# Splitting the softmax finish from the PV step, copying some transposes on VectorE, and moving the weight loads of one FFN to another DMA queue

### What is the reference?

```python
x = x + L0_attn_a(layernorm(x))   # 16 heads, each block of 128 queries sees 384 keys
x = x + L0_ffn(layernorm(x))      # down(silu(gate(x)) * up(x)), hidden 3072
x = x + L0_attn_b(layernorm(x))   # local window (256 keys) plus 16 strided global keys
x = x + L0_ffn(layernorm(x))
x = x + L1_attn_a(layernorm(x))   # causal, up to 1152 keys per block, learned relative bias
x = x + L1_ffn(layernorm(x))      # w1/w2 gate, two hidden 4096x4096 layers, w3
x = x + L1_attn_b(layernorm(x))   # full attention, 2048 keys, position bias
x = x + L1_ffn(layernorm(x))
# attention: scores -> softmax -> attn @ v
```

### Which lines change?

Three edits. (1) In the layer-0 FFN the loads of gate, up and down weights are issued by SyncE in place of GpSimd. (2) In `emit_pv2`, which serves three of the four attentions (a, layer 0; a and b, layer 1), the copies of transposed groups alternate: even groups stay on ScalarE, odd groups go to VectorE. A group is up to four 128-wide chunks of keys. (3) In all four attentions `finish_softmax` of the pending block n-1 is emitted ahead of the scores of block n, and only its transposes and value products stay behind block n's exponential.

```diff
-    wd_done = dma(sp, c, "gpsimd", "wd",
+    wd_done = dma(sp, c, "sync", "fwd",
...
-            lg = dma(sp, c, "gpsimd", f"w{dbl}", [
+            lg = dma(sp, c, "sync", f"fw{dbl}", [
...
+            if gi % 2:
+                sev2 = c.S("ev")
+                sev2.n += 1
+                pt_done = ("ev", sev2.n)
+                c.pt_free[pb] = pt_done
+
+                def ptevac(v, pb=pb, tr_v=tr_v, slot=slot, sw=sw, gn=gn):
+                    v.wait_ge(smm.h, tr_v)
+                    wait(v, c, "mm", sw)
+                    v.tensor_copy(slot[:, 0:gn * 128],
+                                  c.pt[pb][:, 0:gn * 128]).then_inc(c.sem["ev"].h, 1)
+                sp.on("vector", ptevac)
+            else:
...
+                    a.copy(slot[:, 0:gn * 128],
+                           c.pt[pb][:, 0:gn * 128]).then_inc(sac.h, 1)
+                sp.on("scalar", ptevac)
...
-    def _l0a_flush(pend):
+    def _l0a_fin(pend):
+        blk, par, strips, kc_list = pend
+        pr = finish_softmax(sp, c, strips)
+        for h in (0, 1):
+            war[(blk, h, "recip")] = strips[h]["recip_done"]
+        return pr
+
+    def _l0a_pv(pend, p_ready):
...
             strips = []
+            pend_pr = _l0a_fin(pend) if pend is not None else None
             for h in (0, 1):
                 pbk = (nb * 2 + h) % 4
...
             if pend is not None:
-                _l0a_flush(pend)
+                _l0a_pv(pend, pend_pr)
```

More of the change, by code:

```diff
@@ L299, in mms @@
                     gf=gate_free, uf=up_free, lr=ln_ready):
-                te.wait_ge(c.sem[f"w{dbl}"].h, lg)
+                te.wait_ge(c.sem[f"fw{dbl}"].h, lg)
                 te.wait_ge(sev.h, lr)
@@ L365, in mmd @@
                     te.wait_ge(sev.h, hd)
-                    te.wait_ge(c.sem["wd"].h, wd)
+                    te.wait_ge(c.sem["fwd"].h, wd)
                     wait(te, c, bf[0], bf[1])
@@ L609, in emit_pv2, with ptevac @@
             sw = slot_war.get((h, (g0 // 4) % 2), 0)
[L610 to L620, removed]
+            if gi % 2:
[10 more added lines that the diff above has]
+            else:
+                sac = c.S("ac")
+                sac.n += 1
+                pt_done = ("ac", sac.n)
+                c.pt_free[pb] = pt_done
+                def ptevac(a, pb=pb, tr_v=tr_v, slot=slot, sw=sw, gn=gn):
+                    a.wait_ge(smm.h, tr_v)
+                    wait(a, c, "mm", sw)
+                    a.copy(slot[:, 0:gn * 128],
+                           c.pt[pb][:, 0:gn * 128]).then_inc(sac.h, 1)
+                sp.on("scalar", ptevac)
             pv_last = 0
@@ L719, in _l0a_flush @@
         nb = blk % TT
-        p_ready = finish_softmax(sp, c, strips)
-        for h in (0, 1):
-            war[(blk, h, "recip")] = strips[h]["recip_done"]
         pv_v = emit_pv2(sp, c, [p_str2[0][par], p_str2[1][par]], p_ready,
@@ L731, in _l0a_flush @@
                 pv_v)
+    def _l0a_flush(pend):
+        _l0a_pv(pend, _l0a_fin(pend))
     pend = None
@@ L913, in emit_attn_l0b, with _l0b_fin @@
     seq = 0
-    def _l0b_flush(pend):
+    def _l0b_fin(pend):
         blk, par, strips, stripsg, kc_list = pend
[L917 to L920, removed]
+        pr = finish_softmax(sp, c, strips)
+        prg = finish_softmax(sp, c, stripsg)
         for h in (0, 1):
@@ L923, in _l0b_flush, with _l0b_pv @@
             war[(blk, h, "grecip")] = stripsg[h]["recip_done"]
+        return (pr, prg)
+    def _l0b_pv(pend, prs):
+        blk, par, strips, stripsg, kc_list = pend
+        p_ready, pg_ready = prs
+        pp = blk // TT
+        nb = blk % TT
         pv_v = emit_pv_l0b(sp, c, [p_str2[0][par], p_str2[1][par]],
@@ L933, in _l0b_flush @@
                 pv_v)
+    def _l0b_flush(pend):
+        _l0b_pv(pend, _l0b_fin(pend))
     pend = None
@@ L1000, in emit_attn_l0b @@
             stripsg = []
+            pend_pr = _l0b_fin(pend) if pend is not None else None
             for h in (0, 1):
@@ L1052, in emit_attn_l0b @@
             if pend is not None:
-                _l0b_flush(pend)
+                _l0b_pv(pend, pend_pr)
             pend = (blk, par, strips, stripsg, list(range(lo // 128, hi // 128)))
@@ L1200, in emit_attn_l1b, with _l1b_fin, _l1b_pv @@
     seq = 0
-    def _l1b_flush_pv(pend, _st={}):
+    def _l1b_fin(pend):
+        blk, par, strips = pend
+        pr = finish_softmax(sp, c, strips)
+        for h in (0, 1):
+            war[(blk, h, "recip")] = strips[h]["recip_done"]
+        return pr
+    def _l1b_pv(pend, p_ready):
         blk, par, strips = pend
@@ L1216, in _l1b_flush_pv @@
                                p * S + nb * 128:p * S + (nb + 1) * 128], pv_v)
+    def _l1b_flush_pv(pend):
+        _l1b_pv(pend, _l1b_fin(pend))
     for p in range(8):
@@ L1267, in emit_attn_l1b @@
             strips = []
+            pend_pr = _l1b_fin(pend) if pend is not None else None
             seg_done = {0: 0, 1: 0}
@@ L1318, in emit_attn_l1b @@
             if pend is not None:
-                _l1b_flush_pv(pend)
+                _l1b_pv(pend, pend_pr)
             pend = (blk, par, strips)
@@ L1440, in emit_attn_l1a, with _l1a_fin, _l1a_pv @@
     eb = 0
-    def _l1a_flush(pend):
+    def _l1a_fin(pend):
+        blk, par, strips, kc_list = pend
+        pr = finish_softmax(sp, c, strips)
+        for h in (0, 1):
+            war[(blk, h, "recip")] = strips[h]["recip_done"]
+        return pr
+    def _l1a_pv(pend, p_ready):
         blk, par, strips, kc_list = pend
@@ L1457, in _l1a_flush @@
                 pv_v)
+    def _l1a_flush(pend):
+        _l1a_pv(pend, _l1a_fin(pend))
     pend = None
@@ L1575, in emit_attn_l1a @@
             strips = []
+            pend_pr = _l1a_fin(pend) if pend is not None else None
             for h in (0, 1):
@@ L1617, in emit_attn_l1a @@
             if pend is not None:
-                _l1a_flush(pend)
+                _l1a_pv(pend, pend_pr)
             pend = (blk, par, strips, list(range(p_start // 128, p_end // 128)))
```

### What does the profiler show before the change?

The page is one execution under the profiler, slowest core; times in us unless marked ns, Lnnn a source line. Parts: engine busy times, 40 slices in busy tenths (PEclk is TensorE's granted clock), DMA queues, the critical chain, the costliest instruction groups (busy, mean ns, idle before and its releaser), DMA issues.

```text
span 18626.5 us, 186800 instructions; the slowest of 8 cores (18428.5 to 18626.5 us)
## 1 busy us (share of the span) xinstructions
PE 11412.5 (61%) x51968; PEld 5326.6 (29%) x52584; DVE 4543.7 (24%) x10155; ACT 3475.3 (19%) x7070; POOL 468.8 (3%) x582
## 2 busy tenths in 40 slices
PE   3441067444774545459789795454545458898988
PEld 1220023222332222124343442222222223434434
DVE  2330022444224444430000003333333331000000
ACT  1330011221112222221001002333333321010000
POOL 0000021000210000000000000000000000000000
PEclk8555588556885555569999996555555557799878
DMA  4008943001333232336556561000000014565555
GB/s 69 5 2 103 119 122 95 7 4 50 112 82 109 97 109 95 109 111 141 125 131 138 126 132 44 6 6 6 6 6 6 5 40 113 116 138 126 128 113 118
DMA packets 3025904, 1476.32 MB, mean 79 GB/s; under 512 B 2729304, under 2 KB 2879064, under 8 KB 3021572
## 3 DMA queue, kind: packets, MB, share of 16 engines
q1 hardware_dynamic: 2901300, 1189.58, 25.5%
q0 software_dynamic: 123664, 274.74, 9.6%
HBM read 1422.13 MB, written 313.79 MB: 93 GB/s over the span
## 4 chain that ended last, share of the span: by engine, by line
PE 48%; DMA 14%; issue 12%; DVE 10%; ACT 9%; another core or an unknown queue 5%; DVEq 1%; ACTq 0%; SPq 0%; POOL 0%; POOLq 0%
PE ps L1818 17%; PE ps L635 6%; ACT arena_bf L618 5%; PE ps L420 5%; PE pt L603 5%; DMA arena_bf<-c_f1h 4%; ACT arena_bf L546 3%; PE ps L1861 3%; DMA arena_bf<-c_f1w 3%; PE ps L1754 2%; DMA e_scr<-arena_f 2%; DVE stat L534 2%; PE ps L1760 2%; DVE arena_f L519 2%
## 5 line engine op out<-in xcount | busy, mean ns | idle before, releaser
L1818 PE MATMUL ps<-arena_bf 128*128 128x512 bf16 x16056 | 3815.0, 398 | 175.8 <-DMA arena_bf<-c_f1h 95.8
L1818 PEld LDWEIGHTS ps<-arena_bf 128*128 128x128 bf16 x16384 | 1642.2, 101 | 2348.6 <-issue 1136.3
L635 PE MATMUL ps<-arena_bf 128*64 128x128 bf16 x6560 | 1149.3, 285 | 1665.9 <-ACT arena_bf L618 1665.5
L603 PE MATMUL pt<-c_ident,arena_bf 128*128 128x128 bf16 x6560 | 1004.1, 301 | 1852.3 <-DVEq L575 1805.9
L546 ACT ACTIVATE arena_bf<-arena_f,stat 128x256 bf16<-128x256 f32 (+6 forms) x1280 | 1129.0, 882 | 2830.0 <-DVE stat L534 2358.8
L635 PEld LDWEIGHTS ps<-arena_bf 128*64 128x64 bf16 x6560 | 828.7, 127 | 2121.7 <-issue 2100.3
L618 ACT COPY arena_bf<-pt 128x512 bf16<-128x512 bf16 (+3 forms) x1856 | 995.4, 536 | 2290.0 <-PE pt L603 2286.6
L1876 DVE SCALAR_TENSOR_TENSOR arena_f<-ps,arena_f 128x256 f32<-128x256 f32 x128 | 54.4, 425 | 4685.1 <-PE ps L1861 4685.1
L603 PEld LDWEIGHTS pt<-c_ident,arena_bf 128*128 128x128 bf16 x6560 | 560.2, 126 | 2165.5 <-issue 1995.6
L534 DVE TENSOR_REDUCE stat<-arena_f 128x1 f32<-128x256 f32 (+6 forms) x1280 | 1127.4, 889 | 108.5 <-DVE arena_f L519 3.7
L1302 DVE SCALAR_TENSOR_TENSOR arena_f<-ps,arena_bf 128x512 f32<-128x512 f32 x1024 | 624.8, 682 | 1993.5 <-PE ps L1283 1555.1
(11 more groups left out here) (125 smaller groups left out, 8283.4 us busy)
## 6 DMA issues: line engine op xcount, KB each, us to landing
arena_bf<-c_f1h SPq DMA_DIRECT2D x512, 1024.0 KB, 7.1
e_scr<-arena_f SPq DMA_DIRECT2D x256, 512.0 KB, 2.9
arena_bf<-c_f1w SPq DMA_DIRECT2D x512, 256.0 KB, 3.7
arena_f<-e_scr SPq DMA_DIRECT2D x128, 576.0 KB, 3.8
xbuf<-xa SPq DMA_DIRECT2D x128, 512.0 KB, 4.0
arena_bf<-c_f1w SPq DMA_DIRECT2D x32, 2048.0 KB, 9.1
arena_bf<-c_f0g POOLq DMA_DIRECT2D x192, 256.0 KB, 3.8
arena_bf<-c_f0u POOLq DMA_DIRECT2D x192, 256.0 KB, 4.0
```

The source lines that it names most:

```text
L603: te.transpose(c.pt[pb][:, u * 128:(u + 1) * 128], p[:, j * 128:(j + 1) * 128], c.ident[:, :]).then_inc(smm.h, 1)
L635: te.matmul(c.ps[a_banks[h]][64 * h:64 * h + 64, 0:qw], v_tm[:, kc * 1024 + 64 * hh: kc * 1024 + 64 * hh + 64], slot[:, u * qw:(u + 1) * q ...
L1818: ins = te.matmul(c.ps[pbk][:, :], hb[dbl][:, k * 128:(k + 1) * 128], src[:, k * 512:(k + 1) * 512], start=(k == 0), stop=(k == HB - 1))
```

### What were the times without the change?

| | before |
|---|---|
| median of 2 runs | 18840.17 us (18756.9 to 18923.43) |
| the profiled execution, its own time | 18628.04 us |
| its span on the slowest core | 18626.5 us |
| PE busy | 11412.5 us (61%) |
| DVE busy | 4543.7 us (24%) |
| ACT busy | 3475.3 us (19%) |
| POOL busy | 468.8 us (3%) |

### What did the forecast say?

The prediction took all four attentions as latency chains with no engine full. Its terms, -180 - 72 - 30 + 45 - 25 + 65 = -197 us, gave about 18640 us, range 18480 to 18830.

### What happened to the run time?

The edit saved 5.6% of the run time.

The changed kernel takes 17777.93 us (median of 11 runs, 17601.94 to 18140.96), the kernel before 18847.99 us (median of 10). The ratio is 0.9436, 95% interval 0.9376 to 0.9496: 5.6% faster, some 1060 us (950 to 1180 by the interval). Some executions are slow for any kernel, with one die at a lower granted clock, and the ratio compares only those that aren't.

A forecast was written before the change was run, and what follows sets the result against it.

The forecast's parts named there:

- Alternating the copies brings nothing: In the attentions' transposed-group copies: no gain from alternating engines, as TensorE still waits for each group's copy before the next transpose.
- nothing is gained: Early normalisation in attention b, layer 1: no gain at the first copy, as ScalarE runs from second exponential to copy without pause.
- Attention b, layer 1: 45 us lost: Two normalisations, some 1.95 us, between last copy and next scores' evacuation, where 1.62 us lie: 0.35 us a block lost.
- Attention b, layer 0: 1.4 us a block, 180 us: Four normalisations, 2.0 us, leave the path between last maximum and first copy; 0.5 us overrun before next scores; 128 blocks.
- Attention a, layer 0: 0.57 us a block, 72 us: ScalarE's idle time waiting for the transposes before the copy goes, gaining 0.57 us a block, 72 us.
- Attention a, layer 1: 30 us: Gain from the split of the softmax finish, estimated at 0.25 us a block, 30 us.
- 25 us won by the queue: Layer-0 FFN: weights loaded through SyncE's queue may take 25 us off both passes together; weight waits were 105.7 us per pass.
- 65 us lost by its order: Layer-0 FFN, SyncE's in-order list: loads behind stores and layer-norm loads; six boundaries of about 5.5 us, two starts of 16.

### Why was the prediction wrong?

The main cause of the gain: in every block the first copy of transposed probabilities no longer waits for anything but the block's last maximum. In the two layer-1 attentions and in attention a of layer 0 that takes two edits together. Moved to VectorE, the copy no longer stands in ScalarE's list behind the block's second exponential (2.00 us in attention b of layer 1); and with the normalisation emitted ahead of the scores, it no longer stands behind two normalisations in VectorE's. In attention b of layer 1, with both, the copy starts at the end of the maximum, where before it started 2.27 us later. With the early normalisation and all copies on ScalarE it's still 2.27 us later; with alternating copies and the normalisation in its old place, 1.97. The spans of the four attentions, each from the first block's cast of its output to the last block's, fell in sum by 287 us with the early normalisation alone, by 138 us with the alternating copies alone and by 958 us with both: over half of the gain is only there when both locks on that copy are opened. With the early normalisation and one single copy of each block moved to VectorE, 884 us of the 958 remained (ratio 0.9448).

The forecast was 18640 us, a gain of 197; measured were 17777.93 us. Point by point:

- **"Alternating the copies brings nothing", and with it "nothing is gained" in attention b of layer 1.** This is the step that failed, and it failed on a misreading of the code. The counter of groups is increased ahead of the test, so it reads 1 at the first group (the "odd groups" of the section on the change are by this counter), and the first, third, ... group of each head goes to VectorE. The prediction put the first on ScalarE. It had seen what holds that copy (ScalarE going from the second exponential to the copy without a pause), and drew from it that the early normalisation gains nothing there. With the first and third group of each head left on ScalarE and the second and fourth on VectorE, the kernel that the prediction had in mind, the ratio was 0.9795 (0.966 to 0.993); the forecast's 18640 of 18840 is 0.989 and lies in that interval. That is partly luck of a wide interval: the attentions of that kernel came out 330 us shorter where the forecast's terms give 237, and the FFN was forecast with the wrong sign.
- **Attention b, layer 1: 45 us lost.** Its layer came out 306 us shorter. The loss was to come from normalisations behind the block's last copy on VectorE. In truth ScalarE makes the last copy, VectorE normalises during it, and then idles 1.83 us before the next scores. The block's period fell by 2.63 us: 2.36 because the first copy starts earlier (2.27 to -0.09 us behind the maximum), 0.17 because VectorE makes it faster (0.42 us against ScalarE's 0.59), and 0.10 from the first value product to the last (15.22 to 15.12). Even with the last copy on VectorE the normalisations overran by 0.17 us a block, not by 0.35, and the period still fell by 0.34.
- **Attention b, layer 0: 1.4 us a block, 180 us.** Right: the period fell from 8.46 to 6.81 us, 1.65 a block, and 203 us in the layer. This attention's copies were VectorE's all along, so here the early normalisation alone is enough: with all other copies on ScalarE the period was 6.81 too.
- **Attention a, layer 0: 0.57 us a block, 72 us.** Right for the early normalisation: with all copies on ScalarE the period fell from 7.59 to 7.07. With one group per head, all copies are first copies there and went to VectorE, and the change reached 5.88, 1.71 us a block and 218 us in the layer.
- **Attention a, layer 1: 30 us.** 235 us, for the same reason as in the other layer-1 attention: by the spans from cast to cast, the early normalisation alone gave 36 us, and with one copy of each block moved to VectorE as well 231.
- **The FFN: 25 us won by the queue, 65 us lost by its order.** Both terms have the right sign, but the sum had not: the two passes together became 33 us shorter where 40 us more were forecast. The losses were near. TensorE waits 7.2 to 7.9 us at each of the six boundaries of token groups, 44 us together, and 14.6 and 12.9 us at the two starts, which by difference cost some 14 us more than before. The gain, for which the prediction gave no working, was undersized: from first to last matrix product, the eight gate and up phases took 114.4 to 121.4 us before and 103.4 to 110.2 after, 8 to 17 us less in each and 93 us in all. Each of their loads took GpSimd 0.88 us to issue and takes SyncE 0.36 (gate) or 0.57 us (up). That this is the reason is read from the two traces; no run moved the queue alone.

The lines after show a boundary of token groups in the layer-0 FFN: the loads are issued behind the store of the last residual tile, and TensorE waits for them.

```profile
2424.66 0.32 SPq L119 DMA_DIRECT2D xb<-xnew  x1
2425.22 0.37 SPq L119 DMA_DIRECT2D arena_bf<-c_f0g  x1
...
2430.99 3.57 PE L305 MATMUL ps<-ln_fm,arena_bf 128*128 128x512 bf16 x8 [7.29 <-DMA arena_bf<-c_f0u]
```

Landing changed less with the issuing engine (3.8 and 4.0 us before, 3.4 and 3.9 after, medians of gate and up) than the time to issue did. The Trainium skill's page "DMA: Bandwidth & Descriptors", section "Issuing engines are not separate DMA queues", says that DMAs run on the same 16 DMA engines whichever engine started them, and that starting them from several engines at once saves only the time that it takes to start them. The trace agrees as far as it goes: 0.5 and 0.3 us less to issue, 0.4 and 0.1 us less to land.

The clock isn't the cause: in attention b, layer 1, the granted clock is 0.53 before and 0.54 after, near the lower of TensorE's two levels (1.2 of 2.4 GHz).

One such lock is still shut. After the change, in the same attention, the transposes end at 12014.01 and their copy starts at 12019.43, behind the maxima in VectorE's list, and TensorE idles 6.09 us until it has that copy. No run tried to move the copy ahead of the maxima.

### What carries over to other kernels?

When work waits in the list of an engine, ask what stands before it there, in the kernel as it is and as it will be; an edit that opens one of two locks can look nearly worthless alone. In attention b of layer 1 the early normalisation alone took 0.01 us off a block of 28.74, the alternating copies alone 0.85, and both together 2.63. Take from the code, instruction by instruction, which engine gets the first piece of a split chain: here the early normalisation and one copy of each block (one of eight in that attention) carry over nine tenths of the gain. And when the wait before one instruction grows, look at its neighbours before calling it worse: only the sum over the chain counts.

### What did the runs show of the hardware that was not expected?

- VectorE copies 128x512 bf16 from PSUM to SBUF in 0.42 us, ScalarE in 0.59. With alternating copies, TensorE's idle time before the value products of a block's later groups is 0.74 to 0.85 us behind a copy of VectorE and 0.88 to 0.98 behind one of ScalarE, in the rows read. In attention b, layer 1, alternating with the second and fourth group of a head on VectorE took 0.34 us off a block in which the first copy had not moved.
- In the rows read, ScalarE and VectorE did not take a ready copy out of turn. With the early normalisation and all copies on ScalarE, transposes that ended at 12313.00 were copied at 12320.77, behind an exponential that only began at 12318.65. In the changed kernel, transposes that ended at 12014.01 were copied by VectorE at 12019.43, behind maxima that only began at 12015.05. The Trainium skill's page "PSUM — Partial Sum Buffer", section "Engine vs sequencer instructions", states that the queues of ScalarE and VectorE are strict FIFO; these rows agree, with waits of 7.8 and 5.4 us.
- The same loads are cut up differently by the issuing engine. With 432 loads of 256 KB moved from GpSimd to SyncE, the profile counts 34560 packets fewer on the software queue (123664 to 89104) and 406272 more on the hardware queue (2901300 to 3307572), some 80 and 940 a load, for the same 113 MB. The loads with the many packets landed no later (gate 3.8 to 3.4 us).
